# Five early lookups on GpSimd, and tile 4 of a two-layer interaction tower split in three passes

## The diff under test

Lookups 30 to 34, the first five of tile 3, are issued on GpSimd before pair 1's bias is added instead of in pair 0. All later lookups move up by five places in the same list, seven to a pair up to pair 5 and six after. `SOON` goes from 5 to 4, so tile 4 is treated like tiles 5 to 31: its layer 1 begins at slot 46 in steps of three slots, not at slot 51 in steps of two (ten slots make a pair), with its six steps in three passes; its products and high and low parts are made in pair 3, not pair 4, and its turning comes in pair 4, slot 4, not pair 5, slot 0.

```diff
-SOON = 5
+SOON = 4
...
-LOOKUPS_FIRST = 3 * LOOKUPS
+
+LOOKUPS_FIRST, LOOKUPS_NEXT = 3 * LOOKUPS, 5
...
                 position_sum(0)
+                n = LOOKUPS_FIRST + LOOKUPS_NEXT
+                for k in range(LOOKUPS_FIRST, n):
+                    look_up(k)
                 first_fields(1)
-                n = LOOKUPS_FIRST
                 for p in range(PAIRS):
```

## The program it belongs to

```python
def _cin_layer(x0, xk, W, b):
    out = jnp.einsum('bhd,bmd,shm->bsd', xk, x0, W) + b[None, :, None]
    return jax.nn.relu(out)
e = jnp.stack([tbl_0[ids[:, 0]], ...], axis=1)      # (1024, 39, 16)
x1 = _cin_layer(e, e, W1, b1)                       # (1024, 128, 16)
x2 = _cin_layer(e, x1, W2, b2)
z = jnp.concatenate([x1.sum(axis=-1), x2.sum(axis=-1)], axis=-1)
h = jnp.concatenate([z, dense_ctx], axis=1)
h = jnp.maximum(h @ W_top1 + b_top1, 0.0)
h = jnp.maximum(h @ W_top2 + b_top2, 0.0)
y = h @ W_top3
```

## The kernel as it stood

| what | value |
|---|---|
| time, median of 3 runs | 1215.29 us (1215.28 to 1216.61) |
| profiled execution, time and span | 1222.17 us, 1220.3 us |
| TensorE busy | 1166.2 us (96%) |
| VectorE busy | 1074.5 us (88%) |
| GpSimd busy | 898.1 us (74%) |
| ScalarE busy | 686.0 us (56%) |

### One profiled run, no edit

The page is one execution under the profiler, slowest core; times in us unless marked ns, Lnnn a source line. Parts: engine busy times, 40 slices in busy tenths (PEclk is TensorE's granted clock), DMA queues, the critical chain, the costliest instruction groups (busy, mean ns, idle before and its releaser), DMA issues.

```text
span 1220.3 us, 18895 instructions
## 1 busy us (share of the span) xinstructions
PE 1166.2 (96%) x4946; PEld 898.1 (74%) x4946; DVE 1074.5 (88%) x3817; ACT 686.0 (56%) x2157; POOL 898.1 (74%) x926
## 2 busy tenths in 40 slices
PE   3796999999999999999999999999999999999998
PEld 2474777777777777777777677777777777777765
DVE  4374889999999999999999778999999999999966
ACT  3462546666656656666565555666556656656431
POOL 7677898888888888888888676988886455545431
PEclk9897999999999999999999999999999999999998
DMA  5101111111111111111111011111110000000000
GB/s 178 7 3 6 7 8 8 7 7 7 6 6 7 7 7 6 6 7 6 7 6 7 5 7 5 7 6 7 7 6 5 1 1 1 1 1 1 1 1 1
DMA packets 170249, 11.58 MB, mean 9 GB/s; under 512 B 163630, under 2 KB 169262, under 8 KB 170013
## 3 DMA queue, kind: packets, MB, share of 16 engines
q1 hardware_dynamic: 159901, 7.73, 7.4%
q0 software_dynamic: 10240, 2.64, 3.2%
HBM read 7.92 MB, written 0.00 MB: 6 GB/s over the span
## 4 chain that ended last, share of the span: by engine, by line
PE 62%; DVE 12%; ACT 11%; issue 6%; POOL 6%; SPq 1%; DMA 1%; another core or an unknown queue 0%; POOLq 0%; DVEq 0%; ACTq 0%
PE ps L824 17%; PE ps L825 15%; PE ps L828 15%; DVE acc L717 12%; ACT fy L515 8%; POOL looked L403 4%; PE ps L857 3%; PE ps L780 2%; PE ps L793 2%; PE ps L794 2%; PE ps L796 2%; POOL fy L412 1%; ACT ps L536 1%; PE ps L798 1%; ACT zh L535 1%
## 5 line engine op out<-in xcount | busy, mean ns | idle before, releaser
L717 DVE SCALAR_TENSOR_TENSOR acc<-ps,e,acc 128x128 f32<-128x128 f32 x3200 | 850.0, 341 | 84.1 <-PE ps L828 66.7
L824 PE MATMUL ps<-w2h,x1h 128*128 128x512 f32 (+1 forms) x1280 | 525.7, 411 | 29.6 <-ACT fy L515 13.2
L412 POOL TENSOR_TENSOR fy<-fy 128x512 f32<-128x512 f32 (+1 forms) x256 | 403.2, 1575 | 203.3 <-ACT fy L515 194.9
L825 PE MATMUL ps<-w2l,x1h 128*128 128x512 f32 (+1 forms) x1280 | 496.5, 388 | 0.0
L828 PE MATMUL ps<-w2h,x1l 128*128 128x512 f32 (+1 forms) x1280 | 495.4, 387 | 0.4 <-issue 0.4
L515 ACT ACTIVATE fy<-ps,e 128x128 f32<-128x128 f32 x1536 | 415.7, 387 | 88.2 <-PE ps L828 71.6
L403 POOL DMA_INDIRECT looked<-in_table,rows x320 | 312.4, 976 | 58.1 <-POOL fy L412 23.5
L824 PEld LDWEIGHTS ps<-w2h,x1h 128*128 128x128 f32 x1280 | 241.5, 189 | 136.2 <-DVE acc L717 35.9
L828 PEld LDWEIGHTS ps<-w2h,x1l 128*128 128x128 f32 x1280 | 241.1, 188 | 49.7 <-issue 0.9
L825 PEld LDWEIGHTS ps<-w2l,x1h 128*128 128x128 f32 x1280 | 241.5, 189 | 45.5 <-issue 6.4
L535 ACT ACTIVATE zh<-ps 128x512 fp32r<-128x512 f32 x162 | 100.0, 617 | 238.1 <-PE ps L780 207.9
(11 more groups left out here) (81 smaller groups left out, 626.2 us busy)
## 6 DMA issues: line engine op xcount, KB each, us to landing
e<-looked SPq DMA_DIRECT2D x360, 5.0 KB, 1.9
looked<-in_table,rows POOLq DMA_INDIRECT x320
e<-looked SPq DMA_DIRECT2D x120, 4.5 KB, 1.9
w_st<-in_w SPq DMA_DIRECT2D x1, 1728.0 KB
wt_sb<-in_wt SPq DMA_DIRECT2D x2, 512.0 KB
w_st<-in_w SPq DMA_DIRECT2D x1, 768.0 KB
w_sb<-in_w1a SPq DMA_DIRECT2D x1, 448.0 KB, 3.2
w1b_sb<-in_w1b SPq DMA_DIRECT2D x1, 448.0 KB, 4.1
```

Of the source, the lines that this page charges most:

```text
L412: nc.gpsimd.tensor_tensor(out, a, b, ALU.add).then_inc(s_fsum, 1)
L717: nc.vector.scalar_tensor_tensor(acc[:, sub, :] if m < MD - 1 else y, y, emb(p, sub, m), acc[:, sub, :] if m else fsum[:, p % 2, sub, :], ...
L824: nc.tensor.matmul(y, x1h[:, t % 2, at], w2h[:, cols], start=True, stop=False)
L825: nc.tensor.matmul(y, x1h[:, t % 2, at], w2l[:, cols], start=False, stop=False)
```

## Expected

TensorE, busy 96%, bounds most of the run; at the start its 11.54 us stall counts. 9.0 (GpSimd's lead) less 1.0 (pair 4's late start), plus 1.0, less 0.5 (tile 4): 8.5 us, so 1206.8; range 1201 to 1218.

## Timing with the edit

The kernel needs nearly the same time, 0.33% less.

The change made the kernel a little faster: 1211.04 us median (1210.33 to 1212.59) against 1215.37 us (1214.94 to 1216.61), a ratio of 0.9967 with a 95% interval of 0.9957 to 0.9977. That is 4.3 us, about half of the 8.5 us forecast.

The account below looks back on a forecast made before the run.

Parts of the forecast that it names:

- 8.5 us forecast: Whole kernel: 9.0 less 1.0 for pair 4's late start, plus 1.0, less 0.5, giving 1206.8 us.
- 7.0 us ahead up to pair 4's sum and 9.0 at pair 5's: GpSimd's expected lead, limited because it had no slack but its waits; VectorE already waited 1.80 us at pair 5's sum.
- three waits that were counted as gain: GpSimd's waits of 4.80, 2.24 and later 2.04 us, taken as its only slack.
- idle 7.06 us: GpSimd's gap before pair 1's bias: five early lookups take 5.7 us in it, so the bias is not delayed.
- the 9.0 of the sum: GpSimd's largest lead, at pair 5's sum, taken as the 8.5 us sum's first term.
- 11.5 us and 2.5 more of slow clock: TensorE's stall of 11.54 us goes, and with it about 2.5 us of matmuls at the lower granted clock behind it.
- the 12.9 forecast: Tile 3's last lookup comes 12.9 us sooner, at 79.73; its transfers land near 94, when ScalarE has just got to it.
- the 14 us: Stall of 11.5 us plus about 2.5 us of slow matmuls; not all arrives, as GpSimd gains less.
- VectorE was to wait for GpSimd in pairs 4 and 5: Expected because GpSimd works nearly without a gap there, with seven lookups a pair.
- 0.5 us net: Tile 4's three passes save TensorE 1 us; six VectorE subtractions take 4.1 us, with 0.5 us counted against the gain.
- I had counted 1.13: GpSimd's cost per early lookup: about 0.98 us each with 0.15 between them, 5.7 us for five.

## Afterwards

### Why the prediction was wrong about the size

**The main cause.** In the start of the kernel GpSimd is the limit, and the early lookups are paid for in its time. The forecast had GpSimd running 7.0 us ahead up to pair 4's sum and 9.0 at pair 5's. It ran 2.7 and 2.9 us ahead. These figures, like all comparisons of traces below, are counted from ScalarE's last square of tile 2 (the mark, at 86.52 us in a second execution of the kernel before and at 85.43 in the kernel after). Two things made the difference. The early lookups were not free: five take 5.97 us (56.82 to 62.79 us), and the idle time that they could fill was 3.7 us in one trace of the same GpSimd program and 4.7 us in another, so pair 1's first sum came 1.5 to 2.4 us later behind tile 0's position sums. And of the three waits that were counted as gain only the first went whole: 5.4 us were gained there, and less the 2.4 lost ahead of them this comes near the 2.9 us. With the lookups early, tile 4 left as it was and five lookups fewer in pair 1, the kernel took 1206.36 us, against 1212.15 us for the early lookups alone: 5.8 us for 5.6 us of GpSimd's work.

**The first step that failed: that the five lookups start in GpSimd's idle 7.06 us and do not delay pair 1's bias.** The bias came 4.5 us later (62.79 against 58.27 us). The 7.06 us were in the trace, but they were not the kernel's. In that execution TensorE, VectorE and ScalarE stood still until 47 us and more, TensorE for 3.53 us with a releaser that is no engine of the program, and the granted clock was 0.74 over the 13 us from 43. In another execution of the same kernel the idle time was 1.44 us, and in a kernel that is the same up to there 0.50. The sign was there beforehand: the profiled execution took 1222.17 us where the median of the others was 1215.29. A profile that is 7 us longer than its own median has 7 us somewhere that do not belong in a sum.

**The second step that failed, and the larger term: that GpSimd's waits of 4.80, 2.24 and 2.04 us all turn into gain, which gave the 9.0 of the sum.** They stand before tile 3's products, before pair 2's first sum and before pair 5's first sum. In the second execution of the kernel before they were 4.59, 2.25 and 1.43 us. After the change they were 0, 1.43 and 1.41 us, so 5.4 us went and not 9.1. The first was a wait for the transfers, and these came sooner. The other two are waits for ScalarE's scaled fields. At the start of pair 2 these stand behind the high part of the products that GpSimd has itself just made, and from the products to the sum were 2.9 us (98.04 to 100.94). With five lookups fewer ahead of them it was again 2.9 us (92.97 to 95.84), of them 1.44 idle, so coming earlier does not take this wait away. Of the one at the start of pair 5 the traces show only that it stayed.

**The stall was to go whole, 11.5 us and 2.5 more of slow clock; it went from 11.26 to 8.31.** The transfers did arrive sooner, but by 9.0 us and not by the 12.9 forecast: ScalarE took the embeddings 14.7 us after the mark before and 5.7 after the change. The last lookup started 10.5 us sooner, and the SP queue took 11.6 us for its sixteen issues instead of 10.5. And ScalarE runs its instructions in order, so between them and the fields that free TensorE's bank stands the high part of tile 3's products, which GpSimd makes at the start of pair 2; ScalarE waited another 5.95 us for these. The prediction followed one input of that wait, the transfers, and not the second. TensorE restarted 18.4 us after the mark before and 15.5 after it, a gain of 2.9 us. Behind the stall the granted clock was 0.66 over 9.1 us. After 8.31 us of idle time the fp32r matmuls of 512 columns started 0.43 us apart (1.2 GHz), after 2.17 us 0.23 us apart (2.4 GHz). So the slow matmuls were not saved either. The Trainium skill ("TensorE: Matmul & The Clock Gate", "Why this matters for your kernels") advises against long idle gaps of TensorE between bursts of matmuls, since they bring the lower clock back. These two runs agree.

**That GpSimd would hold back a part of the 14 us was right, the size was not.** Against the mark VectorE began pair 4 2.3 us sooner and pair 5 2.2 us sooner. The mechanism is shown by the kernel with tile 3's products taken 5.8 us forward on GpSimd and nothing else changed: TensorE's stall fell by 5.8 us to 2.49, and VectorE then waited 5.87 us for pair 4's sum; the time stayed at 1210.82 us.

**VectorE was to wait for GpSimd in pairs 4 and 5. It did not.** Its first wait for a sum was 0.80 us, in pair 6. In pair 4 TensorE was itself late by what the stall kept, so the sum was there. In pair 5 it was tile 4: with the early lookups alone VectorE waited 1.79 us for that sum (2.03 before), and with tile 4 in three passes, two of whose subtractions now stand ahead of it in pair 4, VectorE came to it only when it was there.

**Tile 4 was to bring 0.5 us net.** By medians the whole change is 1.1 us ahead of the lookups alone (1211.04 against 1212.15), which fits but is within the two intervals; in the two traces VectorE began pair 7 0.7 us sooner against the mark. What the prediction did not see is that this part cannot stand alone: without the early lookups it cost 9.7 us (1224.68 us), as GpSimd waited 10.77 us for tile 4's transfers.

**The sum.** The traces show 2.9 us between before and after at the start of pair 7, against the mark; the medians show 4.3 with an interval of 2.8 to 5.2 us. Another 1.1 us between these two traces lie ahead of the mark, and they look like the execution's and not the change's: the mark came at 84.7 to 85.5 us in the four traces whose granted clock was 1.00 from 43 to 56 us, and at 86.5 to 87.0 in the three with 0.95 to 0.97 (91.96 in the one that stood still), and kernels with and without the early lookups are in both groups. Where the other 1.4 us of the medians lie, if they are real, was not found: single executions of one kernel differ by up to 3.4 us.

### What to carry to other kernels

Before idle time is spent in a sum, set the profiled execution's own time beside the median, and look for waits that no engine of the program ends; if the two differ by more than the change may bring, measure the gap in a second trace. A wait counts as gain only as far as its own cause goes away: one that the engine brings about itself, through another engine, stays. For a stall, list every input of the instructions that stand in order ahead of the one that ends it, and time each of them; taking away the latest shows the second latest. On an engine without slack, moving work earlier costs as much as adding it until something is taken out in return: with five lookups left for later, and tile 4 left as it was, the same idea gave 8.8 us and not 4.3.

### What the runs showed of the hardware

A lookup on GpSimd costs its issue: 0.94 to 0.98 us of engine time each, and back to back 1.25 us apart with 0.30 us between them, where 0.16 us stand between a sum and a lookup. I had counted 1.13. The Trainium skill ("DMA: Bandwidth & Descriptors", "SWDGE vs HWDGE vs iDMA") says that for transfers issued from GpSimd one of the engine's own cores computes the descriptors in software; the spans of the lookups on GpSimd's timeline agree, and make plain why it pays to count lookups as work. From the start of a tile's last lookup to its embeddings in place were 14.3 to 15.5 us (92.63 to 107.0 before the change, 75.59 to 91.1 after), 10.5 and 11.6 us of them the sixteen issues of the SP queue.
